# A layer of attention with a gated mixture of experts: input chunks split in two, key queries held eight deep, experts placed four units later

### Which function is being tuned?

```python
x = L0_attn_x                                # (16, 256, 128)
xn = layernorm(x)
q = (xn @ w_q.T).reshape(16, 256, 16, 8)     # 16 heads of 8 channels
k, v = xn @ w_k.T, xn @ w_v.T                # one key and one value head, shared
attn = softmax(einsum('bshd,btd->bhst', q, k) * softmax_scale)
s = einsum('bhst,btd->bshd', attn, v).reshape(16, 256, 128) @ w_out.T
t = xn * rsqrt(mean(xn * xn) + eps) * norm_scale
logits = t @ gate_w + gate_b                 # 8 experts, the best 2 of each token
y = sum over the 2 chosen experts of p * (swiglu(t @ w1 + b1) @ w2 + b2)
out = x + s * silu(xn + y)
```

### What was edited?

- **Chunks.** Five of the nine chunks (tiles 0 to 15) are prepared ahead of the first maximum. The other four are prepared in the loop, two at w = 5 and two at w = 6, and their PSUM results go through the ring of three banks, as do the first ones. The statistics of these four stand between the reductions of w = 2. (w counts the unit whose maxima are taken: unit u of the exponentials runs with w = u+4, as before.)
- **Norms.** The subtraction and scaling of chunks 2 to 8 is an ACT activation with scale and bias; DVE makes the bias. POOL now splits the queries of chunks 1 to 8 and DVE those of chunk 0.
- **Queries.** `qs` has eight slots; SP issues the load of unit u+7 first of all in unit u. Slots for eight units are loaded before the loop.
- **Routing.** Its steps run at w = 7 to 11 (before: w = 3 to 8), three to a reduction; rows are filled at w = 6 to 13.
- **Experts.** They come when 20 units (ten batches) are done, in 39 blocks. x is read back in eight pieces during them.
- **Results.** `yb` has nine slots (before: three), and s has its own slot for every batch. The tanh of batch i comes at unit 22 + 9i//16 (before: 18 + 3i//4). The gate is one DVE instruction, where POOL used two; POOL keeps four instructions a batch.

```diff
-AHEAD = 4
-QS = 6
+QS = 8
+SWITCH = 0
-BLOCKS = TOPK * TOKENS // ROWS + E
+BLOCKS = TOPK * TOKENS // ROWS + E - 1
-YB = 3
+YB = 9
-EXPERTS_AT = 16
+EXPERTS_AT = 20
+LATE = 5
+KEYS_AT, LATE_AT, LATE_KEYS_AT, ROUTE_AT, RANK_AT = 3, 5, 7, 7, 8
 def tanh_step(i):
-    return EXPERTS_AT + 2 + (3 * i) // 4
+    return EXPERTS_AT + 2 + (9 * i) // 16
+def unit_of(w):
+    if w <= 2 or w == SWITCH:
+        return -1
+    return w - 3 if w < SWITCH else w - 4
+def late_chunks(w):
+    return (LATE + 2 * (w - LATE_AT), LATE + 2 * (w - LATE_AT) + 1) if w in (LATE_AT, LATE_AT + 1) else ()
...
+            def reload_x(h):
+                sp.dma_start(x_all[:, 4 * h:4 * h + 4, :], xv[:, 4 * h:4 * h + 4, :]).then_inc(m["xr_in"], 16)
...
+            def attend(u, w):
+                if 1 <= u and u + 7 < UNITS:
+                    load_q(u + 7)
+                if u == EXPERTS_AT + 1:
+                    for r in range(Y_SLOTS):
+                        sp.wait_ge(y_out[r], 32 * len(range(r, BLOCKS, Y_SLOTS)))
+                for i in range(B):
+                    if EXPERTS_AT + max(1, i // 2) == u:
                         load_y(i)
+                if 8 <= w < 12:
+                    write_q(w - 3)
+                if w % 2 == 0 and w <= UNITS:
+                    load_m(w // 2 - 1)
+                if 2 <= w < 12:
+                    fill_pads(w - 2)
...
-            for i in range(B + 2):
-                if i < B:
-                    add_first(i)
-                if 1 <= i <= B:
-                    gate_product(i - 1)
-                if 0 <= i - 2 < POOL_OUT:
-                    gated(i - 2)
-                if i < B:
-                    add_second(i)
-                if 1 <= i <= B:
-                    gate_sum(i - 1)
-                if 0 <= i - 2 < POOL_OUT:
-                    add_x(i - 2)
+            for i in range(B):
+                add_first(i)
+                if i >= 4:
+                    gated(i - 4)
+                add_second(i)
+                if i >= 4:
+                    add_x(i - 4)
...
+            def norm(i):
+                a, n = CHUNKS[i]
+                act.wait_ge(m["nb_ok"], min(i, LATE) - 1)
+                for t in range(a, a + n):
+                    sc.activation(xn_all[:, t, :], xn_all[:, t, :], ACT.Identity, bias=lnb[:, 8, t:t + 1],
+                                  scale=lnb[:, 0, t:t + 1]).then_inc(m["xp_ok"], 1)
...
+                    if w == 2:
+                        statistics(LATE + r)
...
+                    if w == ROUTE_AT and r >= 1 or w == ROUTE_AT + 1 and r < 2:
+                        route(0, 3)
...
+                    if ROUTE_AT + 1 < w <= ROUTE_AT + 4:
+                        route(1, 3)
+                for i in range(B):
+                    if tanh_step(i) + 1 == u:
+                        gate(i)
```

More of the change, by code:

```diff
@@ L385, in _ @@
             load_q(3)
+            for i in range(2, LATE):
+                write_q(i)
+                if i == 2:
+                    for u in range(4, 8):
+                        load_q(u)
             sequence(attend, expert)
@@ L714, in turn_keys @@
                 a, n = KEY_BANKS[i]
-                bank = 3 if i == 0 else ring(("keys", i))
+                bank = ring(("keys", i))
                 pe.wait_ge(m["krow_ok"], (1, 2, 2, 3, 3)[i])
@@ L752, in _, with turn_chunk @@
-            pe.wait_ge(m["xT_sb"], len(CHUNKS))
-            pe.wait_ge(m["q_sb"], len(CHUNKS))
-            pe.wait_ge(m["kv_sb"], len(CHUNKS))
+            def turn_chunk(i):
+                a, n = CHUNKS[i]
+                bank = ring(("xT", i))
+                if i < 2:
+                    pe.wait_ge(m["xn_ok"], a + n)
+                else:
+                    pe.wait_ge(m["xp_ok"], a + n - 4)
+                for t in range(n):
+                    last = te.transpose(ps[:, bank, t * P:(t + 1) * P], xn_all[:, a + t, :], ident[:, :])
+                last.then_inc(m["xT_ps"], 1)
@@ new lines, in chunk @@
+            def chunk(i):
+                n = CHUNKS[i][1]
+                pe.wait_ge(m["xT_sb"], i + 1)
+                if i == 0:
+                    pe.wait_ge(m["wp_in"], 16 * N_WP)
+                    pe.wait_ge(m["w24_ok"], 1)
+                bank = ring(("q", i))
+                te.matmul(ps[:, bank, 0:n * P], wq_sb[:, :], xnT[:, i % 2, 0:n * P], start=True, stop=True
+                          ).then_inc(m["q_ps"], 1)
+                bank = ring(("kv", i))
+                for t in range(n):
+                    last = te.matmul(ps[:, bank, t * 24:(t + 1) * 24], xnT[:, i % 2, t * P:(t + 1) * P],
+                                     w24_sb[:, :], start=True, stop=True)
+                last.then_inc(m["kv_ps"], 1)
```

510 lines of the change are left out of this document (273 added, 237 removed).

### Where does the old version spend its time?

One profiled execution on the slowest core, in us unless ns is written; L12 is line 12 of the kernel. 1 busy time (PEld: TensorE's weight loads), 2 busy tenths in 40 slices (PEclk: granted clock), 3 DMA queues, 4 the chain that ended last, 5 costly groups with the idle time before them and its releaser, 6 DMA issues.

```text
span 503.2 us, 7796 instructions
## 1 busy us (share of the span) xinstructions
PE 397.6 (79%) x2380; PEld 243.5 (48%) x2380; DVE 292.2 (58%) x558; ACT 277.7 (55%) x616; POOL 262.9 (52%) x320
## 2 busy tenths in 40 slices
PE   2685567893995899858999999999158979679894
PEld 1564333341442445337999898986014434234221
DVE  5634988694773767716666666665218667358101
ACT  2247174562672767636666666666217667257673
POOL 3779314220377777701777766767201666366730
PEclk9999565786997989979999999999659898789798
DMA  6211021745152222254666656751711233143100
GB/s 180 77 49 34 0 65 49 285 193 167 45 159 105 87 92 95 91 143 108 165 195 174 174 174 178 193 167 47 226 59 49 89 102 91 64 119 89 34 11 21
DMA packets 48493, 55.92 MB, mean 111 GB/s; under 512 B 11715, under 2 KB 36291, under 8 KB 48326
## 3 DMA queue, kind: packets, MB, share of 16 engines
q1 hardware_dynamic: 43270, 45.84, 30.9%
q0 software_dynamic: 4608, 9.51, 5.4%
q10 hardware_dynamic: 576, 0.08, 0.1%
HBM read 34.86 MB, written 20.08 MB: 109 GB/s over the span
## 4 chain that ended last, share of the span: by engine, by line
PE 44%; DMA 16%; issue 12%; POOL 11%; ACT 6%; DVE 6%; SPq 4%; ACTq 0%; POOLq 0%; DVEq 0%
PE ps L908 14%; DMA qs<-q_dram 14%; PE ps L931 7%; PE ps L795 7%; PE ps L781 5%; PE ps L766 4%; POOL xn_all L413 3%; ACT probs L633 2%; DVE neg L1203 2%; POOL xn_all L487 2%; POOL th L493 2%; PE ps L917 2%; POOL xn_all L482 2%; POOL rows L507 2%; PE ps L744 1%
## 5 line engine op out<-in xcount | busy, mean ns | idle before, releaser
L1203 DVE TENSOR_REDUCE neg<-ps 128x4 f32<-128x1024 f32 x128 | 154.2, 1215 | 95.4 <-PE ps L781 95.3
L633 ACT ACTIVATE probs<-ps 128x512 f32<-128x512 f32 x256 | 141.0, 596 | 88.6 <-PE ps L766 85.4
L781 PE MATMUL ps<-k_stack,qs 72*128 72x256 bf16 x512 | 88.1, 302 | 62.0 <-DMA qs<-q_dram 45.9
L474 POOL DMA_INDIRECT y_dram<-early,xs x80 | 83.9, 1049 | 55.1 <-issue 29.8
L766 PE MATMUL ps<-qs,k_stack 75*128 75x512 bf16 x256 | 95.3, 409 | 6.3 <-ACT probs L633 4.9
L781 PEld LDWEIGHTS ps<-k_stack,qs 72*128 72x128 bf16 x512 | 51.9, 106 | 91.8 <-DMA qs<-q_dram 50.0
L454 POOL DMA_INDIRECT sorted_dram<-rows,pos_i x64 | 61.5, 961 | 44.8 <-DVE eid_i L1149 25.6
L908 PE MATMUL ps<-early,w_st 128*128 128x256 f32 x320 | 77.6, 386 | 2.6 <-ACT early L687 2.4
L795 PE MATMUL ps<-probs,v_all 128*32 128x512 f32 x512 | 77.6, 734 | 0.9 <-ACT probs L633 0.9
L1267 DVE TENSOR_SCALAR early<-ps,b_st 128x256 f32<-128x256 f32 x80 | 35.0, 480 | 49.8 <-PE ps L908 49.8
L908 PEld LDWEIGHTS ps<-early,w_st 128*128 128x128 f32 x320 | 58.8, 194 | 10.4 <-issue 2.8
(11 more groups left out here) (146 smaller groups left out, 399.0 us busy)
## 6 DMA issues: line engine op xcount, KB each, us to landing
w_st<-in_w SPq DMA_DIRECT2D x40, 256.0 KB
qs<-q_dram SPq DMA_DIRECT2D x32, 288.0 KB
sorted_dram<-s_b SPq DMA_DIRECT2D x2, 2600.0 KB, 11.2
xs<-sorted_dram SPq DMA_DIRECT2D x40, 130.0 KB, 3.0
early<-y_dram SPq DMA_DIRECT2D x16, 256.0 KB, 3.9
q_dram<-early SPq DMA_DIRECT2D x16, 192.0 KB, 4.0
out<-rows SPq DMA_DIRECT2D x16, 128.0 KB, 2.3
xn_all<-in_x SPq DMA_DIRECT2D x3, 512.0 KB, 8.4
```

The source lines that it names most:

```text
L474: gp.indirect_dma_start(out=y_dram, out_offset=bass.IndirectOffsetOnAxis(ap=at[:, t, :], axis=0), in_=ys[:, r, t, :], in_offset=None).then ...
L633: sc.activation(probs[:, u % 2, k, :], ps[:, bank, :], ACT.Exp).then_inc(m["exp_ok"], 1)
L781: last = te.matmul(ps[:, 3 + 2 * (n % 2) + i // 2, (i % 2) * S:(i % 2 + 1) * S], qs[0:KROWS, u % QS, at:at + P], k_stack[0:KROWS, b * S:(b ...
L1203: ve.tensor_reduce(neg[:, b % 2, st, h:h + 4], ps[:, 3 + 2 * (n % 2):5 + 2 * (n % 2), :].rearrange("p a (e t) -> p (a e) t", e=2), AX, ALU ...
```

### How long did it take before?

| | |
|---|---|
| Median of 3 executions | 513.49 us (504.22, 513.49, 516.02) |
| Profiled execution | 505.16 us |
| Its span, first to last instruction | 503.2 us |
| Busy: PE, PEld | 397.6 us (79%), 243.5 us |
| Busy: DVE, ACT, POOL | 292.2, 277.7, 262.9 us |
| Mean granted TensorE clock | 0.881 |
| Moved by DMA | 55.92 MB, mean 111 GB/s |

### Faster or slower?

Run time went down by 9.3%.

The changed kernel takes 457.62 us (median of four, 455.61 to 459.3) beside 509.15 for the kernel before (four, 504.22 to 516.02): ratio 0.907, 95% interval 0.899 to 0.915. The profiled execution took 459.3 us, its span is 457.6, against 505.16 and 503.2.

The account below looks back on a forecast made before the run. TensorE sets attention's pace unless late query loads stop it, costing the wait and then half clock. Stage timeline with coupling 449.7, plus 2.0 around it 451.7, plus half of 8.3: 456 us; range 434 to 487.

Parts of the forecast that it names:

- half of the 8.3 us between execution and median: Whole kernel: median stood 8.3 us above the profiled execution; half was added to 451.7, giving 456 us.
- Start: Before the loop: first reduction at 30.5 us (27 to 34) instead of 45.3, exponentials from 61 (55 to 67).
- Units 0 to 6: First seven attention units, with late chunks and routing: 78 us in sum, to 139; bounds 68 and 92.
- The rule against the norms on ScalarE: Skill page gives additions and multiplications to VectorE: sixteen late norms would cost 4.8 us there instead of 6.4.
- First scatter: Unit 7: routing ends about 2.5 us in, last padding issued in the same unit, first scatter at 144.
- Experts: Expert stretch: one block of 2.95 us less gives 118.7, plus 1 for reloading x (0 to 6); end 353.5.
- After them: Experts' end to kernel end: units 20 to 31, last exponential at 432.7, 11.0 more to 443.7.
- coupling: Late stage, POOL, ACT and DVE handing work around: 6 us added, bounds 0 and 20.
- A: Rival: ring of three banks starves PE, clock falls without DMA waits; some 25 us, 481; chance 0.17.
- B: Rival: query loads stay late as SP keeps its order, first-stage waits of 22.0 us remain; about 485; chance 0.06.
- C: Rival: more gained, start at 27 us, first seven units in 68, no coupling; 432 to 437; chance 0.10.
- D: Rival: clock at 1.2 GHz through most attention, ACT hands PE banks late; 539 with sixteen units; chance 0.04.

Follow-up runs that it names:

- 2: Changed kernel with SP issuing loads of queries five units ahead behind the writes, instead of seven ahead and first; eight slots stay: 471.59 us, ratio 0.919.
- 3: Changed kernel with the experts after 16 units instead of 20: 481.87 us, ratio 0.944.
- experiment 4: Changed kernel with norms of chunks 2 to 8 on POOL, ahead of `constants()`, and ACT's first row waiting for all norms: 446.29 us, ratio 0.866.
- 7: Changed kernel with only the 16 late norms (chunks 5 to 8) on GpSimd, the 12 early ones staying on ScalarE: 448.43 us, ratio 0.876.
- 8: Changed kernel with the late norms still on ScalarE, but in pairs between exponentials instead of eight in a row: 455.92 us, ratio 0.894.
- 9: Changed kernel with norms of chunks 2 to 4 on VectorE, late ones on GpSimd, and paddings issued two at a time: 444.07 us, ratio 0.875.
- Experiment 1: Changed kernel with the ten fillings of padding issued two at a time at w = 2 to 6, not singly at 2 to 11: 455.41 us, ratio 0.892.
- 10: Changed kernel with 40 expert blocks instead of 39: 461.1 us, ratio 0.903.
- 11: Changed kernel with the eight loads of x issued after the experts, behind the first loads of results: 462.5 us, ratio 0.912.
- 6: Changed kernel with only the norms of chunks 2 to 4 on GpSimd, `constants()` behind them, late norms on ScalarE: 454.32 us, ratio 0.891.

### Why was the prediction right, and where it was off?

The predicted 456 us stands 1.6 from the median. The mechanisms it named are those that the runs show: queries sent in time (2, 14 us), units under the scatters (3, 24 us), an earlier first reduction (13.1 us in the trace). What the smaller chunks, the slots for results, the later tanh and the gate on DVE each give wasn't tested apart. The closeness is partly luck, better than the steps: against the profiled execution, for which the timeline was made, the sum was 451.7 and the time 459.3. The 7.6 us that the steps missed are partly paid by half of the 8.3 us between execution and median, which I had added and the changed kernel doesn't show (its profiled execution is the slowest of the four).

**Start.** First reduction at 32.2, forecast 30.5 (27 to 34). 1.6 of the 1.7 us between them are a thing that the sum left out: with no norms in POOL's list `constants()` came first, and DVE's instruction of 0.17 us took 1.65 beside it (experiment 4). A norm is issued every 0.39 us on ACT (3.17 us for eight); I took 0.40, and the estimate from the Trainium skill ("ScalarE: Activation LUTs", "What ACT_TABLE_LOAD costs") was 386 ns: the trace agrees. The exponentials' table load starts at 61.2, forecast 61; the 70.7 of the kernel before was that moment too (its first exponential runs at 75.1, the changed kernel's at 62.5).

**Units 0 to 6.** 84.2 us by the windows above against 78, inside 68 to 92. The step that was off is units 1 and 2: "PE 6.0 + 4.6 = 10.6 at full clock, 21 at half; I take 15", then 13. They took 18.4 and 15.3; the other five were 50.5 against 50. My sum counted eight norms as 3.2 us of ACT's busy time. Their price was their place: one block of 3.1 us before a copy for which PE waits, and then half clock. The first 5 to 6 us of unit 1 were at half clock in any case, in 7 as well (last section). Experiment 7 shows it as worth 10.3 us by the end of unit 2, and 8 that the block, not the work, does 8.2 of them.

**The rule against the norms on ScalarE** (the Trainium skill, "ScalarE: Activation LUTs", "Rules for kernel authors") was weighed by size, 4.8 us on VectorE against 6.4 on ACT. The rows of 4, 7 and 9 say more than it: even on POOL, where a norm takes 802 ns, the late ones are 9 us cheaper for the kernel, since nobody waits for POOL there.

**First scatter.** Forecast 144, measured 155.9. Of the 11.9 us, 6.4 are the units before it (unit 6 ends at 145.4). The routing ended 4.9 us into unit 7, where I had 2.5. The rest is a step that failed: "the last piece of padding is issued in the same unit: first scatter at 144" gave the padding no time to land. Its issue is at 146.52, and the time from issue to landing of the two paddings there is 2.8 and 8.5 us (trace of the tile):

```profile
DMA to landing us min/median/max: 2.8/5.6/8.5
```

Experiment 1 takes this away, and the wait list of 4 names it: POOL stands 21.2 us until a padding (`sorted_dram<-s_b`) has landed. That the experts follow the scatters by 86 us (forecast 90) and that the scatters end last held: PE waits 235 to 242.

**Experts.** 121.7 us against 118.7 + 1. The 2.95 us for a block and the 1 for the reload of x stay untested: 10 and 11 fit both, but the same 39 blocks differ by 4.4 us between kernels (112.8 to 117.2).

**After them.** 93.7 us against 90.2 + 6. Clock 0.98, waits before the tanh gone from the list; POOL now stands for DVE's gate instead, L542, 16.4 us, and nobody is held by it long enough to stop PE, which is busy 75.0 of 82.1 us. My 6 us for coupling were 2.5 too many.

**The rivals.** A (the ring starves PE) has the right symptom in the wrong place: a lower clock in units 1 to 3, 5 and 6, but 0.98 from 160 to 230 and in the late stage, with the same ring of three banks. The rule of the Trainium skill cited for it ("TensorE: Matmul & The Clock Gate", "A second HAM failure mode: psum-queue depth-cycling") makes short idles between groups of products the cause. In the places where I read the clock's fall, PE had indeed stood for 1.2 to 3.6 us, but for another engine or a DMA; the cycling itself goes on at a clock of 0.98 from 160 to 230 and after the experts. B (loads stay late) did not occur; experiment 2 makes it occur in part, at 14 us. C and D did not occur.

### What carries over to other kernels?

Where PE is near its limit, the price of work put on another engine was the longest uninterrupted block of it that stood before something PE needs, plus the half-clock stretch behind that wait (7 and 8); busy time doesn't show it. Work with slack belongs on the engine for which nobody waits, even if it is twice as slow there. After a change removes what ended last, look for the next in line before pricing a second edit: early paddings moved the experts' start by 4.9 us alone and by 1.1 together with the norms off ScalarE, since attention and scatters end within a few microseconds of each other. And look at all that an edit moves: the earlier start of 4 and 6 looked like the norms' and was that of the memsets that had changed places with them.

### What did the runs show of the hardware that I had not expected?

The clock column doesn't show every slow stretch. Groups of PE by line in the changed kernel, 61 to 76 us, then 160 to 230 us:

```profile
L842 PE MATMUL ps<-k_stack,qs 72*128 72x256 bf16 x23 | 6.1, 418 | 0.0
...
L856 PE MATMUL ps<-probs,v_all 128*32 128x512 f32 x16 | 3.3, 972 | 0.0
```

```profile
L842 PE MATMUL ps<-k_stack,qs 72*128 72x256 bf16 x168 | 25.5, 274 | 0.0
L856 PE MATMUL ps<-probs,v_all 128*32 128x512 f32 x164 | 21.2, 632 | 0.0
```

The windows of the two stretches, with PEclk behind PE's busy time:

```profile
61.00:76.00 15.00, 12.99 (x52) 1.00 0.23 95
160.00:230.00 70.00, 68.69 (x479) 0.98 0.34 114
```

The same products take 1.5 times as long and follow each other at half the rate (on the chain four of L842 take 0.85 us at 70.19 and 0.44 at 76.28) while the column says 1.00. It is so from the start of the kernel: two products with the query weights take 2.07 us at 16.93 and 1.12 at 77.85 (shown above).

```profile
16.93 2.07 PE L809 MATMUL ps<-early,wq_sb 128*128 128x512 f32 x2 [0.69 <-ACT early L596]
```

So up to 76 us the changed kernel runs PE at the level of 1.2 GHz and the view doesn't tell; only the durations do. The 0.85 of 61 to 145, and the 1.00 from 70 to 104 in 4, 7, 8 and 9 up to 73 to 75, are too high by that. The kernel before rose early: two products of L744 take 1.92 us at 29.54 and 1.02 at 32.90, with the column at 1.00 for both. It fell again at 49, and from there on the column tells; the earlier trace rows begin at 70.7, so my readings of them stand. The changed kernel thus makes its earlier start with PE at half clock throughout, and what an early rise would give it wasn't tried.

The other: executions of one kernel differ on the same chip by 7 us (forty blocks: 464.11 at a mean clock of 0.943, 456.91 at 0.958) to 16 (kernel before, seven executions: 519.63 at 0.845, 503.88 at 0.871). The clock goes with the time; that its falls are the cause of the spread isn't shown.
